# A decoder layer in two phases: semaphores counted from zero, the second phase's loop written out, some steps of the first phase in another order

**Profiler page.** How to read it: one execution, slowest core, us unless ns; L and a number is a source line. 1 busy time by engine, 2 the same in 40 slices (tenths; PEclk the granted TensorE clock), 3 DMA queues, 4 the chain that set the end, 5 groups by cost and what they waited for, 6 DMA issues and landing times.

```text
span 1122.0 us, 13753 instructions
## 1 busy us (share of the span) xinstructions
PE 1032.4 (92%) x4911; PEld 812.3 (72%) x4920; DVE 720.4 (64%) x1150; ACT 402.6 (36%) x623; POOL 295.3 (26%) x245
## 2 busy tenths in 40 slices
PE   3799999989999868999999899989999999999996
PEld 2677777767777636778777777767777867888885
DVE  4565786785676657868647858565976773654442
ACT  4234333334332233434342344444253533322231
POOL 2347674543224400201322200042100131200021
PEclk9899999999999968999999999999999999999999
DMA  7116664130021044434381244445153327134421
GB/s 265 59 65 238 212 237 147 52 104 10 10 87 38 1 145 161 143 120 164 108 304 40 94 157 150 162 148 206 38 180 135 113 98 258 57 141 155 173 66 56
DMA packets 47861, 142.98 MB, mean 127 GB/s; under 512 B 3496, under 2 KB 14632, under 8 KB 42160
## 3 DMA queue, kind: packets, MB, share of 16 engines
q1 hardware_dynamic: 28720, 118.71, 29.2%
q10 hardware_dynamic: 19072, 23.35, 6.6%
HBM read 114.66 MB, written 27.39 MB: 127 GB/s over the span
## 4 chain that ended last, share of the span: by engine, by line
PE 42%; DVE 14%; issue 3%; ACT 2%; DMA 2%; DVEq 0%; ACTq 0%
PE f_h L106 7%; PE f_h L107 7%; PE f_h L108 7%; PE f_h L2196 4%; PE f_y L106 2%; PE f_y L108 2%; PE f_y L107 2%; DMA f_down_raw<-in_down_stream 2%; DVE f_work L1937 2%; DVE f_q_mem L1957 2%; DVE f_work L1929 2%; PE f_y L2386 1%; PE f_z_sum L106 1%; DVE f_row_max L2007 1%; PE f_z_sum L107 1%
## 5 line engine op out<-in xcount | busy, mean ns | idle before, releaser
L106 PE MATMUL f_h<-f_xT_hi,f_up 128*128 128x512 f32 x352 | 140.6, 399 | 1.0 <-issue 1.0
L107 PE MATMUL f_h<-f_xT_hi,f_up 128*128 128x512 f32 x352 | 138.6, 394 | 0.0
L108 PE MATMUL f_h<-f_xT_lo,f_up 128*128 128x512 f32 x352 | 137.8, 391 | 0.0
L106 PE MATMUL ring<-w_hi,xT_hi 128*128 128x512 f32 x256 | 109.4, 427 | 24.8 <-POOL xT_lo L428 22.3
L1516 POOL TENSOR_TENSOR f_down_lo<-f_down_raw,f_down_hi 128x512 fp32r<-128x512 f32 x44 | 61.0, 1389 | 229.7 <-ACT f_down_hi L1566 229.7
L1723 ACT ACTIVATE f_work<-f_h 128x512 f32<-128x512 f32 x88 | 52.4, 596 | 172.9 <-PE f_h L2196 116.6
L1929 DVE TENSOR_TENSOR f_work<-f_work,f_weightT 128x512 f32<-128x512 f32 x88 | 65.6, 746 | 73.8 <-ACT f_work L1723 73.7
L1527 POOL TENSOR_TENSOR weights<-weights,f_rows 128x512 f32<-128x512 f32 (+1 forms) x24 | 31.2, 1331 | 294.6 <-ACT f_rows L1648 186.0
L1937 DVE TENSOR_TENSOR f_work<-f_h,f_work 128x512 f32<-128x512 f32 x88 | 60.9, 692 | 71.6 <-PE f_h L108 65.5
L108 PE MATMUL ring<-w_lo,xT_hi 128*128 128x512 f32 x256 | 102.7, 401 | 0.0
L107 PE MATMUL ring<-w_hi,xT_lo 128*128 128x512 f32 x256 | 102.3, 400 | 0.0
(11 more groups left out here) (315 smaller groups left out, 2280.0 us busy)
## 6 DMA issues: line engine op xcount, KB each, us to landing
f_up<-up_scratch SPq DMA_DIRECT2D x44, 1408.0 KB, 6.2
f_down_raw<-in_down_stream ACTq DMA_DIRECT2D x44, 256.0 KB, 3.5
x_tok<-x_scratch SPq DMA_DIRECT2D x7, 1024.0 KB, 9.3
scaled_w<-in_up_stream SPq DMA_DIRECT2D x6, 704.0 KB, 5.3
up_scratch<-q_mem SPq DMA_DIRECT2D x6, 704.0 KB, 3.7
up_scratch<-scaled_w SPq DMA_DIRECT2D x6, 704.0 KB, 3.1
x_tok<-in_x SPq DMA_DIRECT2D x4, 1024.0 KB, 5.5
out<-x_tok SPq DMA_DIRECT2D x8, 512.0 KB, 3.2
```

The source lines that it names most:

```text
L106: pe.matmul(out, lhs_hi, rhs_hi, start=start, stop=False)
L107: pe.matmul(out, lhs_lo, rhs_hi, start=False, stop=False)
L108: return pe.matmul(out, lhs_hi, rhs_lo, start=False, stop=stop)
```

**Starting point.**

- time, median of 3 runs (lowest to highest): 1122.92 us (1122.57 to 1123.58)
- the profiled execution's own time: 1123.99 us
- its span, first to last instruction: 1122.0 us
- granted TensorE clock, mean: 0.974
- busy: TensorE, VectorE, ScalarE, GpSimd: 92%, 64%, 36%, 26%

**Reference program.**

```python
x = layernorm(x + attention(x))      # linear attention, 16 heads of 32
x = layernorm(x + expert(x))         # smooth-quantised int8 two-layer map, weights of its own in each batch
x = layernorm(x + mixture(x))        # dense layer 512 -> 1408 -> 512 with 8 low-rank adapters, top 2 of a token

# attention, per batch and head; q, k, v, g are biased projections of x, q and k rotated
q, k = elu(rope(q)) + 1, elu(rope(k)) + 1
for each chunk of 64 tokens:
    S += k.T @ v;  Z += k.sum()                  # running state
    out = sigmoid(g) * (q @ S) / (q @ Z + 1e-6)
attention = out @ Wo.T + bo

# expert, twice (512 -> 512, silu(gate) * up, 256 -> 512):
s = sqrt(max|x| / max|w|) per channel;  xs = x / s;  ws = w * s
x_scale, w_scale = max|xs| / 127, max|ws| / 127 per row
y = round(xs / x_scale) @ round(ws / w_scale).T * x_scale * w_scale.T

# mixture, experts e = 0..7, weight we = softmax over the two chosen, else 0
out += we * ((h := silu(h1(e)) * h3(e)) @ w2.T + 2 * h @ A2[e].T @ B2[e].T)
```

**Patch.** The semaphores count from zero: `PRIMED` is gone from every wait, and a wait that would be for zero is left out by an `if`. The priming ahead of phase 1 is gone. At the border `clear` clears the same 39 semaphores, dealt to the five engines anew, and raises none. The second phase's loop becomes a Python loop, so that all four batches are written-out code with constant waits. In phase 1, ScalarE rounds the first token tile ahead of the first two weights; the copy `qT_out` stands ahead of `deviation` at the end of a batch; GpSimd scales the four pieces of expert 0's weights together behind `rotate` in tile 8; and VectorE's `row_scale` of expert 0 goes behind the mask in tiles 8 and 9, its rounding and clamp to the start of tiles 9 and 10.

```diff
-def prime(nc, semaphores, used):
+def clear(nc, semaphores, used):
     def part(eng, n):
-        share = sorted(semaphores[n::5], key=lambda semaphore: semaphore.num)
-        for semaphore in share:
-            if semaphore.num in used:
-                eng.sem_clear(semaphore)
-        for semaphore in share:
-            eng.sem_inc(semaphore, PRIMED)
+        for semaphore in [semaphore for semaphore in semaphores if semaphore.num in used][n::5]:
+            eng.sem_clear(semaphore)
...
-        prime(nc, primed, ())                                    # ahead of phase 1
...
-                act.wait_ge(s_updated, PRIMED + 2 * g)           # so in every wait
+                if 2 * g:
+                    act.wait_ge(s_updated, 2 * g)
...
+            x_hi(0)                                              # ScalarE
             weight_hi(0)
             weight_hi(1)
-            x_hi(0)
             x_hi(1)
...
+                if more:                                         # ScalarE, end of a tile
+                    qT_out(g + 1)
                 if ends_batch(g) and more:
                     deviation(batch_of(g))
-                if more:
-                    qT_out(g + 1)
...
-                if g == 8:                                       # GpSimd, ahead of rotate
-                    scale_weights(0, (0, 1))
...
-                    scale_weights(0, (2, 3))                     # GpSimd, behind it
+                    scale_weights(0, range(TT))
...
-                if g == 8:                                       # VectorE, ahead of mask_state(g, 1)
-                    row_scale(0, 0)
                 if g == 9:
-                    row_scale(0, 1)
+                    round_rows(0, 0)
+                    clamp(0, 0)
+                if g == 10:
+                    round_rows(0, 1)
+                    clamp(0, 1)
...
                 if g == 8:                                       # VectorE, behind it
-                    round_rows(0, 0)
+                    row_scale(0, 0)
                 if g == 9:
-                    round_rows(0, 1)
+                    row_scale(0, 1)
...
-                if g == 8:                                       # VectorE, behind attT_lo(g)
-                    clamp(0, 0)
-                if g == 9:
-                    clamp(0, 1)
...
-            with eng.Fori(0, B - 2) as b:                        # batches
-                hidden(b, True)
-                between(b, True, True)
-            hidden(B - 2, True)
-            between(B - 2, True, False)
-            hidden(B - 1, False)
-            between(B - 1, False, False)
+            for b in range(B):
+                hidden(b, b < B - 1)
+                between(b, b < B - 1, b < B - 2)
```

More of the change, by code:

```diff
@@ L486, in _ @@
             split(1)
[L487 removed]
+            pool.wait_ge(consts_loaded, CONSTS)
             rotate(0, 0)
@@ L902, in row_scale @@
                 link = linked(which, 3 + 2 * i)
-                dve.wait_ge((x_scaled, w_scaled)[i][which], PRIMED + (TT if i else 1))
+                dve.wait_ge((x_scaled, w_scaled)[i][which], (TT if i else 1))
                 link(dve.tensor_reduce(row_max[:, i, :], scaled[i][:, :, 0:C], AX.X, ALU.max,
@@ L1054, in q_transposed @@
                 k, free, _ = own(g, QT)
-                pe.wait_ge(feat_ready, PRIMED + 2 * g + 1)
-                pe.wait_ge(drained[k], PRIMED + free)
+                pe.wait_ge(feat_ready, 2 * g + 1)
+                if free:
+                    pe.wait_ge(drained[k], free)
                 for i in range(NG):
@@ L1090, in att_transposed @@
                 k, free, _ = own(g, AT)
-                pe.wait_ge(att_ready, PRIMED + g + 1)
-                pe.wait_ge(drained[k], PRIMED + free)
+                pe.wait_ge(att_ready, g + 1)
+                if free:
+                    pe.wait_ge(drained[k], free)
                 for i in range(NG):
@@ L1111, in maxima @@
                     k, free, _ = experts(which, item)
-                    pe.wait_ge((x_top_ready, w_top_ready)[i][which], PRIMED + 1)
-                    pe.wait_ge(drained[k], PRIMED + free)
+                    pe.wait_ge((x_top_ready, w_top_ready)[i][which], 1)
+                    if free:
+                        pe.wait_ge(drained[k], free)
                     for c in range(CHANNELS[which] // P):
@@ L1118, in channel_rows @@
             def channel_rows(which):
-                pe.wait_ge(s_ready[which], PRIMED + 1)
+                pe.wait_ge(s_ready[which], 1)
                 for i, item in enumerate((RS, SS)):
                     k, free, _ = experts(which, item)
-                    pe.wait_ge(drained[k], PRIMED + free)
+                    if free:
+                        pe.wait_ge(drained[k], free)
                     for c in range(CHANNELS[which] // P):
@@ L1130, in transposed @@
                 for j in range(pairs):
-                    pe.wait_ge(q_ready[which], PRIMED + i * pairs + j + 1)
+                    pe.wait_ge(q_ready[which], i * pairs + j + 1)
                     k, free, _ = experts(which, ((XT0, XT1), (WT0, WT1))[i][j])
-                    pe.wait_ge(drained[k], PRIMED + free)
+                    if free:
+                        pe.wait_ge(drained[k], free)
                     half = ring[k][:, :].bitcast(BF16).rearrange("p (c t m) -> p c t m", c=2, t=TT)
@@ L1142, in weights_quantised @@
                 k, free, _ = experts(which, SW)
-                pe.wait_ge(scale_ready[which], PRIMED + 2)
-                pe.wait_ge(drained[k], PRIMED + free)
+                pe.wait_ge(scale_ready[which], 2)
+                if free:
+                    pe.wait_ge(drained[k], free)
                 for t in range(TT):
@@ L1752, in hidden @@
                         quantised(b, 1, 1)
-                    if expert and f == 9 and not (isinstance(b, int) and b == B - 2):
+                    if expert and f == 9 and b != B - 2:
                         load_weights(b + 1, 0)
@@ L1816, in wait @@
                     ins.then_inc(semaphore, 1)
-                    dve.wait_ge(semaphore, PRIMED + before + level[0])
+                    dve.wait_ge(semaphore, before + level[0])
                 return wait
@@ L2202, in b_expert @@
             def b_expert(b):
-                return not (isinstance(b, int) and b == B - 1)
+                return b != B - 1
             def adapters_second(b, f):
-                pe.wait_ge(act_lo_ready, PRIMED + 2 * tiles(b, f) - 1)
+                pe.wait_ge(act_lo_ready, 2 * tiles(b, f) - 1)
                 if f == 0:
-                    pe.wait_ge(um_ready, PRIMED + 4 * b + 4)
+                    pe.wait_ge(um_ready, 4 * b + 4)
                     if b_expert(b):
                         for item in (RS0, SS0):
-                            pe.wait_ge(drained[BANK[item]], PRIMED + freed(b, item) + 1)
+                            pe.wait_ge(drained[BANK[item]], freed(b, item) + 1)
                 matmul_split(pe, z_ps[1][:, :], weights(f, 0, A2), weights(f, 1, A2), second_hi[:, :], second_lo[:, :],
@@ L2248, in x_transposed @@
                 if c == 0:
[L2249 to L2253 removed]
+                    if b:
+                        pe.wait_ge(e_normed, TT * b)
+                        pe.wait_ge(silu_ready, 2 * b * FT)
+                if c == 1 and b:
+                    pe.wait_ge(act_ready, 2 * b * FT)
                 k, n = slot(b, XC0 + c)
[L2255 removed]
+                if n:
+                    pe.wait_ge(drained[k], n)
                 for t in range(TT):
@@ L2334, in expert_bank @@
                 if EXPERT_ORDER.index(key) < RING:
-                    pe.wait_ge(y_added, PRIMED + TT * b)
-                pe.wait_ge(e_drained[k], PRIMED + before)
+                    if TT * b:
+                        pe.wait_ge(y_added, TT * b)
+                if before:
+                    pe.wait_ge(e_drained[k], before)
                 return k
```

533 lines of the change are left out of this document (276 added, 257 removed).

**Estimate beforehand.** TensorE, busy 92% of the span, was taken to bound the kernel through its few standstills; 3.7 + 5.5 + 4.8 + 2.5 + 3.4 = 19.9 us off the 1122.92 median gave 1103.0, range 1099 to 1108.6.

**Effect.** Change in run time: -1.7%.

The changed kernel takes 1102.20 us (median of 6 runs, 1100.95 to 1107.52) against 1122.74 for the kernel before (median of 6, 1119.87 to 1123.58). The ratio of the means is 0.9829, with a 95% interval of 0.9806 to 0.9853: 19.2 us less, 16.5 to 21.8 (the medians differ by 20.5). The forecast was 1103.0 in a range of 1099.0 to 1108.6, with a sum of 19.9.

A forecast was written before the change was run, and what follows sets the result against it.

The forecast's parts named there:

- Priming, -3.7: Start of phase 1: without the priming block the first instructions directly follow the opening barrier, 3.7 us less; bounds 0 and 3.7.
- Tokens first, -5.5: First tile: token rounding ahead of the weights brings TensorE's start and the chain behind it forward; 5.5 us, bounds 0 and 6.1.
- The 6.1 for the first matmul: Start: TensorE would next wait for VectorE's first low piece at 12.81 instead of starting at 18.95, 6.1 us earlier.
- again 6.1: Start: ScalarE could round the third weight's first piece to 18.6, against VectorE's low-part start at 24.73, 6.1 us earlier.
- Expert 0's steps, -4.8: Phase 1, tiles 8 to 10: moved steps end tile 8's wait before the transposes; 4.8 us less, bounds -5.3 and 0.
- a small loss: Tile 9: rounding and clamp ahead of the mask add 2.2 us at most against 2.06 idle, 0 to 0.2; tile 10's hidden.
- The base of 26.60: Tile 8's period between first state updates in the profiled kernel before, expected to fall to about tile 3's 21.31.
- the sentence that tile 3, with the same load of GpSimd at the same place, still takes 21.31: Phase 1: argued that GpSimd's four pieces together, taken as 5.1 us, match tile 3's split_up of 4.61.
- The rival with 8%: Tiles 8 and 9: GpSimd's packed pieces hold up VectorE's rotated sums, losing 3.3 of the 4.8; 1106.3 us; 8%.
- Border, -2.5: Between the phases: without raising semaphores the release comes at about 403.0 instead of 405.5; 2.5 us less, bounds -2.2 and -2.8.
- Loop, -3.4: Second phase: written-out code removes VectorE's 3.58 us stall at the back edge; 3.4 us less, bounds -3.2 and -3.6.
- the marks: Same point in each batch's down projection, phase 2: 181.23 us apart across the back edge, 178.02 across the loop's exit.

The follow-up runs named there:

- the fifth experiment: Kernel before with the second phase's loop kept for batch 0 alone (one pass) and batches 1 to 3 written out; 1118.05 us, ratio 0.9965.
- the twelfth experiment: Changed kernel with deviation ahead of qT_out again at the batch ends; 1101.03 us (4 runs).
- the first three experiments: Kernel before with one part each: without the first priming, 1118.76 us; first token tile rounded ahead of the weights, 1118.29; expert 0's steps moved, 1119.72.

**Why the prediction held, step by step.**

- **Priming, -3.7:** 3.7 at the first instructions and at tile 1, 3.6 by the ratio. Right.
- **Tokens first, -5.5:** 4.6 in the trace, 5.4 (3.7 to 7.0) by the ratio. The mechanism was right. The 6.1 for the first matmul was mis-sized, 4.8 in the trace, since the earlier step set off GpSimd's low part beside VectorE's cast (+1.2); the step "again 6.1" for the third weight (4.7) rested on the same 6.1. How much of this is lost at tile 1 the runs don't tell, as the spread there is 1.8; nor do they tell the 7.9 of the two parts together from 3.7 + 4.6.
- **Expert 0's steps, -4.8:** 3.5 at one clock, 2.3 to 2.5 of it in tile 8 and 1.0 to 1.1 in tiles 9 and 10, for which the prediction had a small loss. The term was too large, by two errors. The base of 26.60 held a half-clock stretch that the same code doesn't have in four other executions (1.3), and the sentence that tile 3, with the same load of GpSimd at the same place, still takes 21.31 was no cover: four pieces took 6.57 there, not 5.1, and 1.5 of TensorE's time. The rival with 8% was the better picture of this tile, at half its price.
- **Border, -2.5:** from the release of phase 1 to that behind the clears, 1.3 in the changed kernel; 2.5 less. It wasn't run alone, but every trace agrees: from the first clear to phase 2's first matmul it takes 3.83 to 3.87 in the six executions that raise semaphores there, and 1.36 to 1.38 in the seven that clear once and raise none. Right.
- **Loop, -3.4:** 3.9 between the marks, above the bound of 3.6, and 4.4 (2.7 to 6.2) by the ratio. The mechanism was right; the base was a long one: the 178.02 of the earlier trace rows is 0.9 shorter in the changed kernel, and in the ten executions without a jump back both distances lie at 176.3 to 177.8. The loop's exit isn't the reason: in the fifth experiment it stands between the first two marks, and they are 177.34 apart, against 177.27 with no loop at all.

By the ratios, the four parts run alone make 3.6 + 5.4 + 3.1 + 4.4 = 16.5; with the border's 2.5 from the traces 19.0, against 19.2 for all together; each of these carries 1 to 2 us of uncertainty. By the traces, at one clock, they make 3.7 + 4.6 + 3.5 + 3.9 + 2.5 = 18.2. The traces of before and after differ by more, 22.7, since they also differ in the clock: 0.9 is what the half-clock stretch of tile 8 left behind tile 10, and tile 12, which no edit but the swap touches, took 23.72 at a mean clock of 0.93 before and 22.25 at 1.00 after (22.24 in the twelfth experiment, without the swap). A further 1.1 comes early in phase 2 and 1.4 in its last two batches, where the change has no step; their cause stays open. That the total came so near the forecast is partly luck: one term was too large by 1.3, another too small by 0.5 or more, and the rest agree within the spread of the runs.

**What to carry to other kernels.**

Before a stage's length becomes the base of a term, look at the granted clock in that stretch, and compare with a tile of the same code: a half-clock stretch of one execution is not the code's. Before two traces are compared, see how far traces of the same code differ at that place. When a step moves earlier, list what it releases, and which instruction of another engine that will then run beside. A first tile is set by the whole chain to the first result that the steady state needs, so work that nobody needs yet (here the fifth weight) belongs behind it.

**What the runs showed of the hardware.**

- A rounding copy of 128x512 on VectorE took 0.43 alone and 1.59 to 1.62 when a GpSimd subtraction of 1.26 to 1.27 had begun just before it; beside GpSimd's scaled pieces a rotated sum went from 0.68 to 1.77, and a minimum with a constant from 0.43 to 1.40. The Trainium skill (SBUF — State Buffer, "Who interferes with whom") says that casts and operations with a scalar can take the shared port pair as well, so not only those with two inputs in SBUF, of which the prediction spoke; the rows of the copy and of the minimum agree.
- The same code at the same place ran at the full clock in some executions and at half of it for some 3 us in others (tile 8: 25.2 to 25.3 against 26.60; tile 12: 22.24 to 22.33 against 23.72 to 23.93), behind the same idling of TensorE (2.13 to 2.15 and 1.48 to 1.49). Six runs of the changed kernel spread over 6.6 us: 1100.95 to 1102.45 at mean clocks of 0.977 to 0.979, 1105.27 and 1107.52 at 0.974 and 0.975.
- A jump back in a loop held TensorE's queue for 3.79 us (3.38 to 3.68 in the first three experiments) and VectorE's for 3.3, ScalarE's for 0.2 (617.8 to 618.1 for the two instructions). TensorE's jump at the loop's exit took 0.08.
